# Extra full-width TensorE products ahead of each group of natural scores in a first cross-attention

### What does this kernel compute?

```python
q = heads(hidden_states @ W_q)
k_t = heads(text_ehs @ W_k)
v_t = heads(text_ehs @ W_v)
scores_t = jnp.einsum('bhsd,bhtd->bhst', q, k_t) * attn_scale
probs_t = jax.nn.softmax(scores_t, axis=-1)
text_out = jnp.einsum('bhst,bhtd->bhsd', probs_t, v_t)
...
qsem = jnp.einsum('bhst,bte->bhse', probs_t, text_ehs)
qsem = _l2norm(qsem)
sem = jnp.einsum('bhse,bne->bhsn', qsem, ip_n)
fused = attn_scores + SEM_SCALE * sem
probs_ip = jax.nn.softmax(fused, axis=-1)
```

### What does the change do?

Ahead of each group of natural scores, TensorE now computes products of the 128 krep columns of lane r with 512 query columns, into bank r, for the four lanes in turn. There are six rounds of four ahead of the first group of an element, and three rounds of four ahead of each of the other three. They stand behind the waits of the group. Each is a start and a stop in one, and nothing reads its result: the natural scores overwrite the parts of the banks that are read later. In all this is 4 elements x (24 + 12 + 12 + 12) = 240 products of 32 rows, 128 output partitions and 512 columns. No other engine gets or loses an instruction.

```diff
@@ -1402,6 +1402,10 @@
                     need_at(q0_ready, NG * (b + 1))
                     need_at(krep_ready, NG)
                 rows = slice(i * P, (i + 1) * P)
+
+                for _ in range(6 if i == 0 else 3):
+                    for r in range(GH):
+                        mm(bank[r], krep[lane[r], b, 0:P], qrep(b, 0)[lane[r], :], start=True, stop=True)
                 for j in range(NG):
                     for r in range(GH):
                         last = mm(bank[r][:, KT * j:KT * (j + 1)], qrep(b, j)[lane[r], rows],
```

### What did one profiled run look like?

How to read it: one execution, slowest core, us unless ns; L and a number is a source line. 1 busy time by engine, 2 the same in 40 slices (tenths; PEclk the granted TensorE clock), 3 DMA queues, 4 the chain that set the end, 5 groups by cost and what they waited for, 6 DMA issues and landing times.

```text
span 1379.5 us, 19099 instructions
## 1 busy us (share of the span) xinstructions
PE 1258.0 (91%) x7544; PEld 777.2 (56%) x7544; DVE 800.1 (58%) x1547; ACT 496.4 (36%) x723; POOL 485.6 (35%) x278
## 2 busy tenths in 40 slices
PE   4698989878779999999999999999998899999898
PEld 3443444432345556655566556665556576767587
DVE  4244354536256755567556765567522978787484
ACT  1143435233124443334433444334422454443211
POOL 2022524330315465554445444444540342222100
PEclk9565568665669999999999999999999999999799
DMA  5000010100000000000000000000200000000000
GB/s 123 1 19 20 0 39 1 48 1 0 1 0 19 1 20 1 1 1 1 1 1 1 0 1 1 1 1 1 77 1 22 11 20 1 2 1 1 1 10 29
DMA packets 17719, 16.68 MB, mean 12 GB/s; under 512 B 4428, under 2 KB 15072, under 8 KB 17632
## 3 DMA queue, kind: packets, MB, share of 16 engines
q1 hardware_dynamic: 15200, 13.84, 3.7%
q10 hardware_dynamic: 2431, 1.63, 0.4%
HBM read 14.15 MB, written 1.31 MB: 11 GB/s over the span
## 4 chain that ended last, share of the span: by engine, by line
PE 80%; DVE 10%; issue 5%; ACT 2%; POOL 1%; SPq 0%; DMA 0%; POOLq 0%; DVEq 0%; ACTq 0%
PE scores L1634 10%; PE scores L1610 8%; PE scores L1374 7%; PE scores L1323 5%; PE scores L1592 4%; PE scores L1802 3%; PE scores L1667 3%; PE scores L1614 3%; PE scores L1659 3%; PE scores L1324 3%; PE scores L1325 3%; PE scores L1326 3%; PE scores L1885 3%; PE scores L1873 3%; PE scores L1645 2%
## 5 line engine op out<-in xcount | busy, mean ns | idle before, releaser
L1110 DVE TENSOR_REDUCE nmax<-scores 128x2 f32<-128x1024 f32 x160 | 195.3, 1221 | 59.7 <-PE scores L1592 59.7
L627 ACT ACTIVATE attnT<-scores 13x512 f32<-13x512 f32 (+2 forms) x142 | 83.8, 590 | 242.4 <-PE scores L1374 101.7
L737 ACT ACTIVATE prob<-scores 128x1024 f32<-128x1024 f32 x108 | 105.6, 1026 | 166.8 <-PE scores L1614 166.8
L577 POOL TENSOR_TENSOR ksum<-prob 128x1024 f32<-128x1024 f32 x27 | 65.0, 2406 | 233.7 <-PE scores L1645 201.5
L599 POOL TENSOR_TENSOR prob<-prob,inv 128x616 f32<-128x616 f32 x40 | 51.9, 1297 | 192.5 <-DVE inv L1240 192.4
L1634 PE MATMUL scores<-prob,vals 128*64 128x512 f32 x432 | 104.0, 602 | 0.0
L547 POOL TENSOR_TENSOR q_rn<-n2g,minus_half 128x80 f32<-128x80 f32 x4 | 52.6, 13150 | 93.9 <-DVE n2g L953 93.9
L1592 PE MATMUL scores<-k_hi,q_hi 64*128 64x512 f32 x320 | 74.4, 460 | 9.6 <-DVE nmax L1110 4.9
L737 ACT ACTIVATE probT<-scores 128x1024 f32<-128x1024 f32 x52 | 50.8, 1026 | 82.6 <-PE scores L1614 82.6
L925 DVE TENSOR_TENSOR probT<-scores,prob 73x512 f32<-73x512 f32 x54 | 37.0, 685 | 61.3 <-PE scores L1374 60.4
L1610 PE MATMUL scores<-q_hi,k_hi 64*128 64x512 f32 x320 | 64.9, 401 | 6.4 <-issue 6.4
(11 more groups left out here) (303 smaller groups left out, 2813.0 us busy)
## 6 DMA issues: line engine op xcount, KB each, us to landing
resid<-x ACTq DMA_DIRECT2D x4, 320.0 KB, 5.9
w2v<-L_xattn_a_wv SPq DMA_DIRECT2D x1, 1280.0 KB, 6.7
w2k<-L_xattn_a_wk SPq DMA_DIRECT2D x1, 1280.0 KB, 5.6
out<-attnT SPq DMA_DIRECT2D x4, 320.0 KB, 2.5
wo<-L_xattn_a_wo SPq DMA_DIRECT2D x1, 800.0 KB, 4.9
w2o<-L_xattn_a_wo SPq DMA_DIRECT2D x1, 800.0 KB, 7.0
w_room<-L_xattn_a_wq SPq DMA_DIRECT2D x2, 320.0 KB, 3.2
w_room<-L_xattn_a_wq SPq DMA_DIRECT2D x8, 80.0 KB, 3.1
```

Of the source, the lines that this page charges most:

```text
L577: nc.gpsimd.tensor_tensor(total, a[:, 0:2 * BANK], a[:, 2 * BANK:4 * BANK], ALU.add)\
L627: nc.scalar.activation(out, in_, ACT.Copy, scale=scale).then_inc(done.up(), 1)
L737: nc.scalar.activation(ring[(2 * g + c // 2) % 3][:, half:half + 2 * BANK], two, ACT.Exp)\
L1110: nc.vector.tensor_reduce(nmax[:, g % 2, i, 0:D1 + 1:D1], scores[:, 0:2, :], X, ALU.max, negate=True)\
```

### How fast was the old version?

| quantity | value |
|---|---|
| median of 3 executions (lowest, highest) | 1379.8 us (1373.02, 1382.14) |
| the profiled execution: time | 1381.19 us |
| the profiled execution: span | 1379.5 us |
| TensorE matmul busy | 1258.0 us (91%), 7544 products |
| VectorE busy | 800.1 us (58%) |
| ScalarE busy | 496.4 us (36%) |
| mean granted TensorE clock | 0.886 |
| L1407 (natural scores) | 320 products, between 47.7 and 273.4 us |
| chain that ended last | PE 80%, DVE 10%, issue 5% |

### What was expected?

TensorE, busy nearly throughout and mostly at half clock, was taken to bound the first attention. About 25 us of added products against 36 us given back by the clock summed to -11 us: 1368 us, range 1338 to 1400 us.

### Faster or slower?

Change in run time: +1.3%.

The changed kernel takes 1395.55 us (median of 4 executions, 1389.45 to 1401.21), the kernel before 1378.61 us (median of 4, 1373.02 to 1382.14). The ratio is 1.0126, with a 95% interval of 1.0063 to 1.0188: the change costs about 17 us. The profiled execution of after took 1399.57 us, with a span of 1397.9 us.

A forecast was written before the change was run, and what follows sets the result against it.

The forecast's parts named there:

- What bounds the stage: First attention: TensorE bounds it, busy nearly throughout and mostly at half its clock; six slots take 25.8 us.
- The price of the added products: Ahead of the natural scores: 60 rounds of four products cost about 25 us, between 18 us (full clock) and 34 us (half).
- That they lie on the path: First attention: the added rounds stand in front of work that VectorE waits for, so their time counts in full.
- What the clock gives back: Slots around the natural scores: a clock held or raised there saves some 53 us, of which 36 us were expected.
- The way to the other side: Added rounds neither hold nor raise the clock, all paid at half speed: near 1410 us; slower by over 1% had 0.22.

### Why was the prediction wrong?

The prediction was 1368 us, a gain of 11 us, as the sum of 25 us of added products and 36 us that a higher clock would give back. Measured were 1395.55 us, 17 us more than before.

- **What bounds the stage.** Right: TensorE at half clock bounds the first attention. With eight more products put behind the first group, into the time in which TensorE waits for VectorE, six slots took 20.0 instead of 33.3 us once the clock was full.
- **The price of the added products.** Right in sum, by luck: two misses cancel. They were put at 25 us. In the trace three times 24 products took 2.73 us, once 24 took 1.48 us, and the twelve groups of 12 took about 1.43 us each: 26.8 us. A round of four at half clock was put at 0.57 us and measured 0.46 to 0.48 us, but all rounds except one set of six ran at half clock, where a mixture had been assumed.
- **That they lie on the path.** Right. VectorE waits for the group behind them, and then TensorE waits for VectorE. The pieces of the first attention that hold the natural scores grew by 27.5 us.
- **What the clock gives back.** This is the step that failed. The text expected the clock to be "held or raised at the natural scores" in about two thirds of the slots, worth 36 us. The trace shows 6.9 us, in one element, by an earlier rise in slots 0 to 8, away from the natural scores, and even that may be chance. The three stretches of six slots behind a first group still took 29.25, 33.27 and 33.28 us (25.78, 29.43 and 29.43 us before), nearly all at half clock. What full clock is worth was not overrated: it was put at about 10 us for such a stretch, and with that wait filled two of them took 19.96 and 19.63 instead of 33.3 us. But only three elements have such a stretch, and four were counted. The way to the other side, that the rounds neither hold nor raise the clock, came close to what happened; it was put at 1410 us, with 34 us of products where 27 us were measured.
- **Why it failed.** The prediction had named the place itself, that the clock is half "when TensorE waits for VectorE", and noted that these waits remain, but took them only as a discount. Behind the first group TensorE idles for 2.0 us until VectorE has read the banks, and products ahead of the group leave that wait as it is. Two things went wrong. In elements 2 and 3 the clock was already half, by a fall in an earlier wait of 3.8 us, and the 24 products did not raise it. In element 1 it was still full past the group, and it fell 0.5 us behind the wait, at 115.8 us.

The main cause of the measured outcome is therefore this: about 27 us of products were added on the critical path, and they gave back almost no clock, because they stood ahead of a wait that they leave open and behind which the clock was half again. Two runs with the same work show it. With eight more products of 128 rows put ahead of the first group, beside the change, the kernel took 1396.41 us; with the same eight behind the group, in the wait, it took 1364.44 us, 13 us under the kernel before. In the first of these the clock rose in element 2 during the added rounds and was half again after the wait of 2.02 us. In the second there was no wait behind the group, and the clock, once up, stayed full for 55 us. The traces of all runs say the same for elements 1 to 3. Eight times the clock was full as a first group ended and TensorE then had to wait, and each time it had fallen by 1.9 us behind the wait at the latest. Six times the wait was filled, wholly or but for 0.3 us; the clock was full there or rose right behind, and each time it then stayed full for at least 6.8 us. With the wait filled and none of the 240 products, the kernel took 1367.95 us, so the fill brings most of the gain over the kernel before, and it does so without the change. The rounds ahead of the first group alone cost 9 us, and those ahead of the other three groups alone 12.6 us.

The Trainium skill, TensorE: Matmul & The Clock Gate, "HAM oscillation — how this bites in real kernels", tells of a kernel whose clock falls anew in every wait for a DMA between bursts of products. It puts these waits at about 3 to 5 us. The traces here agree in kind, but not in size and not everywhere: waits of 2.0 us for VectorE came ahead of falls, and in element 1 of the kernel before the clock fell at 104.96 us, as the group ended, with no wait over 0.61 us ahead of it.

A smaller part was not foreseen at all. The 6.9 us that came back in element 1 were partly lost at once. The faster slots brought two VectorE instructions under two of GpSimd, and they took 3.09 instead of 0.97 us, which lengthened a wait of TensorE by 2.12 us. The prediction did not look at GpSimd, which is busy for only 35% of the span.

One thing bounds how finely all this can be read. The times of the executions of one kernel spread by up to 20 us (1376.49 to 1396.89 us with the rounds ahead of the first group alone), and only one execution of each has a trace. The mean granted clock, which every execution has on record, goes with the time. With the kernel before, the executions at 1372.6 to 1373.1 us had 0.898 to 0.900, and those above 1381 us had 0.886 to 0.888; the two ends of the spread just named had 0.903 and 0.883. The traces show where such a difference can lie. Slots 0 to 8 of element 0, where no natural scores stand near, took 27.0 us in four of the eight kernels and 20.3 to 20.6 us in the other four, by a rise of the clock near 91 us in the kernel before and near 78 us with the rounds of the later groups alone. What sets the moment stays open, and differences of about 7 us between two traces may be chance. The gap of 32 us between products ahead of the wait and in it is not: the slowest of four executions with the wait filled (1364.92 us) is 27 us below the fastest of four with the products ahead (1391.89 us).

### What carries over to other kernels?

Extra products that are to keep TensorE's clock up belong into the waits in which it idles, where they cost nothing up to the length of the wait; ahead of the work that another engine is waiting for they cost their full time and leave the wait in place. Before such a change is priced, look in windows of 1 us at what TensorE did just before each fall of the clock, whether it was busy or idle, and what releases it next. Most falls here had a wait of 1 to 4 us in or just ahead of them, but not all, so one fall is not enough to name the cause. Where a stage gets faster, look at which fixed-length work of the other engines, such as a long GpSimd instruction, it will now run into.

### What did the runs show of the hardware that was not expected?

- A wait of about 2 us was enough ahead of a fall from 2.4 to 1.2 GHz (in the changed kernel at 115.8 us, 0.5 us behind it, and with eight products ahead at 202.6 us, within it), and one of 0.98 us with only the first wait filled (at 180.3 us). With the added rounds and the filled wait together, one gap of 0.98 us was followed by a fall (118.7 us) and another was not (194.9 us). In element 1 the clock also fell while TensorE was working, behind idle times of no more than 0.61 us: at 104.96 us before, at 103.7 us with the rounds ahead of the first group alone, and at 110.3 us with 64 columns.
- After a fall half clock lasted for 33 to 61 us in the kernel before, although TensorE worked nearly without a gap (busy share 1.00 in 27 of the 28 windows of 1 us from 186 to 214 us).
- Four products of 32 rows on four lanes cost 0.46 us a round with 512 columns and 0.22 us with 64 (1.30 us for six rounds), both at half clock: an eighth of the columns cost half of the time.
- VectorE instructions of 0.48 and 0.49 us took 1.38 and 1.71 us under GpSimd instructions of 1.25 and 1.66 us, though VectorE was busy for only 57% of the span and GpSimd for 35%.
